# Mamba-2 mixer with FFN, one core: two weight loads per group placed behind transfers of turned squares, and the order of four other engines edited

## What was changed

SyncE's loop over steps is replaced by a written-out list. Most of its order is that of the loop; in the first unit (e = 0) the second weight tile of c6 is no longer loaded between the store and the load of the squares of c6, but between those of c7, and the first tile of c7 moves from there to a step later. The tile of c5 is loaded behind the decay of c6, and the four loads of `wo` are spread. On ACT, POOL and DVE some forty calls change place with a neighbour, and `skip` on POOL gets one more wait, for the `y` of the step before. TensorE's order is not edited.

```diff
 # SyncE, per group; before, from the loop, e = 0 (tiles by the step that uses them):
-    eac 2; decay 5; store 4; load_w c4; load_wo 0,1,2,3; load_blocks 4; load_w c5
-    eac 3; decay 6; store 5; load_w c6[0]; load_blocks 5
-           decay 7; store 6; load_w c6[1]; load_blocks 6
-    eac 5; decay (1,0); store 7; load_w c7[0]; load_blocks 7; load_group
-    eac 6; decay (1,1); load_w c7[1]
 # and after:
+                load_wo(g, 1, 1)
+                load_eac(sp, g, 0, 2)
+                load_decay(sp, g, 0, 5)
+                store_blocks(g, 0, 4)
+                load_w(g, STEP_TILES[0][4][0])
+                load_wo(g, 1, 0)
+                load_wo(g, 1, 2)
+                load_wo(g, 1, 3)
+                load_blocks(g, 0, 4)
+                load_decay(sp, g, 0, 6)
+                load_w(g, STEP_TILES[0][5][0])
+                load_eac(sp, g, 0, 3)
+                store_blocks(g, 0, 5)
+                load_w(g, STEP_TILES[0][6][0])
+                load_blocks(g, 0, 5)
+                load_decay(sp, g, 0, 7)
+                store_blocks(g, 0, 6)
+                load_blocks(g, 0, 6)
+                load_eac(sp, g, 0, 5)
+                load_decay(sp, g, 1, 0)
+                if not last:
+                    load_group(sp, g + 1)
+                store_blocks(g, 0, 7)
+                load_w(g, STEP_TILES[0][6][1])
+                load_blocks(g, 0, 7)
+                load_eac(sp, g, 0, 6)
+                load_decay(sp, g, 1, 1)
+                load_w(g, STEP_TILES[0][7][0])
+                load_w(g, STEP_TILES[0][7][1])
...
 # ACT, e = 0
-                drain_proj(g, STEP_TILES[0][3][0], (1,))
                 split_hi(g, STEP_TILES[0][5][0])
                 silus(g, [STEP_TILES[0][3][0]], (0,))
-                save_half(g, 2)
+                drain_proj(g, STEP_TILES[0][3][0], (1,))
                 high_gated(step(g, 0, 3))
                 squares(g, 0, 3)
+                drain_proj(g, STEP_TILES[0][4][0], (0,))
                 gaps(g, 0, 7)
-                drain_proj(g, STEP_TILES[0][4][0], (0,))
                 silus(g, [STEP_TILES[0][3][0]], (1,))
+                save_half(g, 2)
...
 # POOL
             def skip(g, e, c):
 
+                wait(pool, y_ready, step(g, e, c))
...
                 gate_y(g, 0, 3)
-                split_lo(g, STEP_TILES[0][5][0])
                 decayed_tokens(g, 0, 5)
                 if g:
                     inv_rms(g - 1, 7)
                 skip(g, 0, 4)
+                split_lo(g, STEP_TILES[0][5][0])
...
 # DVE, e = 0
                 tap(g, STEP_TILES[0][4][0], 0, 2)
-                tap(g, STEP_TILES[0][4][0], 0, 3)
                 total(g, 0, 4)
                 turn_blocks(g, 0, 7)
                 tap(g, STEP_TILES[0][4][0], 1, 1)
+                tap(g, STEP_TILES[0][4][0], 0, 3)
+                state_sum(g, 0, 4)
                 tap(g, STEP_TILES[0][4][0], 1, 2)
-                state_sum(g, 0, 4)
                 tap(g, STEP_TILES[0][4][0], 1, 3)
...
```

More of the change, by code:

```diff
@@ L82 @@
 assert PRE_ITEMS % BANKS == 0 and GRP_ITEMS % BANKS == 0 and GRP_W % 2 == 0
-WO_LOADS = {STEP_TILES[0][4][0].n: (0, 1), STEP_TILES[1][4][0].n: (1, 0)}
 def wait(eng, sem, value):
@@ L501, in _ @@
             load_decay(sp, 0, 0, 3)
[L503 to L516, removed]
+            load_w(0, LOOP_TILES[2])
+            load_w(0, LOOP_TILES[3])
             sp.wait_ge(toks_stored, 16)
@@ L522, in body @@
             def body(g, last):
[L523 to L557, removed]
@@ new lines, in body @@
+                load_decay(sp, g, 0, 4)
+                if g == 0:
+                    store_blocks(0, 0, 2)
+                    load_blocks(0, 0, 2)
+                store_blocks(g, 0, 3)
+                load_w(g, STEP_TILES[0][2][0])
+                load_blocks(g, 0, 3)
+                load_w(g, STEP_TILES[0][3][0])
+                if g == 0:
+                    sp.dma_start(acc[:, 0, :], x_tok[:, 0, :]).then_inc(acc_loaded, 16)
+                load_wo(g, 1, 1)
+                load_eac(sp, g, 0, 2)
@@ new lines, in body @@
+                load_decay(sp, g, 0, 5)
[7 more added lines that the diff above has]
+                load_w(g, STEP_TILES[0][5][0])
+                if g == 0:
+                    sp.dma_start(acc[:, 1, :], x_tok[:, 1, :]).then_inc(acc_loaded, 16)
+                load_eac(sp, g, 0, 3)
@@ new lines, in body @@
+                store_blocks(g, 0, 5)
+                load_w(g, STEP_TILES[0][6][0])
+                load_blocks(g, 0, 5)
+                if g == 0:
+                    sp.dma_start(acc[:, 2, :], x_tok[:, 2, :]).then_inc(acc_loaded, 16)
+                load_decay(sp, g, 0, 7)
+                store_blocks(g, 0, 6)
+                load_blocks(g, 0, 6)
+                if g == 0:
+                    sp.dma_start(acc[:, 3, :], x_tok[:, 3, :]).then_inc(acc_loaded, 16)
+                load_eac(sp, g, 0, 5)
@@ new lines, in body @@
+                load_decay(sp, g, 1, 0)
[4 more added lines that the diff above has]
+                load_blocks(g, 0, 7)
+                if g == 0:
+                    sp.dma_start(acc[:, 4, :], x_tok[:, 4, :]).then_inc(acc_loaded, 16)
+                load_eac(sp, g, 0, 6)
+                load_decay(sp, g, 1, 1)
+                load_w(g, STEP_TILES[0][7][0])
+                load_w(g, STEP_TILES[0][7][1])
@@ new lines, in body @@
+                if g == 0:
+                    sp.dma_start(acc[:, 5, :], x_tok[:, 5, :]).then_inc(acc_loaded, 16)
+                load_eac(sp, g, 0, 7)
+                load_decay(sp, g, 1, 2)
+                store_blocks(g, 1, 1)
+                load_blocks(g, 1, 1)
+                if g == 0:
+                    sp.dma_start(acc[:, 6, :], x_tok[:, 6, :]).then_inc(acc_loaded, 16)
+                load_decay(sp, g, 1, 3)
+                store_blocks(g, 1, 2)
+                load_w(g, STEP_TILES[1][1][0])
@@ new lines, in body @@
+                load_blocks(g, 1, 2)
+                if last:
+                    sp.wait_ge(dskip_done, carried(g, 0, 7))
+                    for dst, src in ((ffn_w_sb, ffn_w), (lora_a_sb, lora_a), (lora_b_sb, lora_b),
+                                     (bias_sb, bass.AP(tensor=ffn_bias.tensor, offset=0, ap=[[0, P], [1, HID]])),
+                                     (lw[:], lora_w)):
+                        sp.dma_start(dst, src).then_inc(ffn_loaded, 16)
+                load_w(g, STEP_TILES[1][1][1])
@@ new lines, in body @@
+                if g == 0:
+                    sp.dma_start(acc[:, 7, :], x_tok[:, 7, :]).then_inc(acc_loaded, 16)
+                if not last:
+                    load_channels(sp, 2 * g + 2, 0)
+                    load_unit(sp, 2 * g + 2, 0)
+                load_eac(sp, g, 1, 1)
+                load_decay(sp, g, 1, 4)
+                store_blocks(g, 1, 3)
+                if not last:
+                    load_w(g, STEP_TILES[1][1][2])
+                load_blocks(g, 1, 3)
+                if not last:
+                    load_w(g, STEP_TILES[1][2][0])
@@ new lines, in body @@
+                load_eac(sp, g, 1, 2)
+                load_decay(sp, g, 1, 5)
+                store_blocks(g, 1, 4)
+                if not last:
+                    load_w(g, STEP_TILES[1][3][0])
+                load_blocks(g, 1, 4)
+                if not last:
+                    load_w(g, STEP_TILES[1][4][0])
+                    load_wo(g + 1, 0, 0)
+                    load_wo(g + 1, 0, 1)
+                    load_wo(g + 1, 0, 2)
+                    load_wo(g + 1, 0, 3)
+                    load_w(g, STEP_TILES[1][5][0])
@@ new lines, in body @@
+                load_eac(sp, g, 1, 3)
+                load_decay(sp, g, 1, 6)
+                store_blocks(g, 1, 5)
+                if not last:
+                    load_w(g, STEP_TILES[1][5][1])
+                load_blocks(g, 1, 5)
+                load_decay(sp, g, 1, 7)
+                store_blocks(g, 1, 6)
+                if not last:
+                    load_w(g, STEP_TILES[1][6][0])
+                load_blocks(g, 1, 6)
+                load_eac(sp, g, 1, 5)
+                if not last:
+                    load_decay(sp, g + 1, 0, 0)
@@ new lines, in body @@
+                store_blocks(g, 1, 7)
+                if not last:
+                    load_w(g, STEP_TILES[1][6][1])
+                load_blocks(g, 1, 7)
+                load_eac(sp, g, 1, 6)
+                if not last:
+                    load_decay(sp, g + 1, 0, 1)
+                    load_w(g, STEP_TILES[1][7][0])
+                    load_w(g, STEP_TILES[1][7][1])
+                load_eac(sp, g, 1, 7)
+                if not last:
+                    load_decay(sp, g + 1, 0, 2)
+                    store_blocks(g + 1, 0, 1)
+                    load_blocks(g + 1, 0, 1)
+                    load_decay(sp, g + 1, 0, 3)
+                    store_blocks(g + 1, 0, 2)
+                    load_w(g + 1, STEP_TILES[0][1][0])
+                    load_blocks(g + 1, 0, 2)
```

(84 more changed lines are left out.)

## What the kernel has to compute

```python
x = L0_attn_x                                   # (2, 512, 512): batch, tokens, hidden
proj = einsum('bsd,ed->bse', x, in_proj_w)      # gate 8192 | h 8192, B 1024, C 1024 | dt 128
hBC = silu(causal_conv4(hBC) + conv_b)          # depthwise, 4 taps
hs, Bm, Cm = split(hBC)                         # 128 heads of 64, 8 groups with a state of 128
dt = clip(softplus(dt + dt_bias), 0, 100);  A = -exp(A_log)
# state-space scan in chunks of 128 tokens
L = exp(segsum(dt * A))
Y = (C B^T * L) @ (hs * dt)                     # within a chunk
  + exp(A_cum) * (C @ carried_state)            # from the chunks before
  + hs * D
g = Y * silu(gate)
g = g * rsqrt(mean(g * g over a group of 1024) + 1e-5) * norm_w
x = layernorm(x + g @ out_proj_w.T)
x = layernorm(x + x @ W.T + bias + lora(x))
```

## Where the time went without the edit

| | |
|---|---|
| time before, median of 3 | 1589.05 us (1588.38 to 1589.33) |
| the profiled execution: its own time, its span | 1593.81 us, 1592.0 us |
| granted TensorE clock, mean of the span | 0.989 |
| busy: PE, DVE, POOL, ACT | 1533.2 (96%), 1375.8 (86%), 1339.2 (84%), 1213.5 us (76%) |
| SyncE's queue waited at a weight load for GpSimd's `w_lo` | 57.5 us in 17 waits, longest 9.1 |
| SyncE's queue waited at a load of squares for the store to land | 73.8 us in 24 waits, longest 6.0 (these two from 500 to 880 us) |
| GpSimd waited at `scale_tokens` for the squares (`xdt <- x_tok_sb`) | 61.1 us in 27 waits, longest 3.9 |
| PE busy in 655 to 755, 755 to 855, 855 to 955, 955 to 1055 us | 95.42, 99.57, 97.59, 99.96 us of 100 |

### One profiled run, no edit

How to read it: one execution, slowest core, us unless ns; L and a number is a source line. 1 busy time by engine, 2 the same in 40 slices (tenths; PEclk the granted TensorE clock), 3 DMA queues, 4 the chain that set the end, 5 groups by cost and what they waited for, 6 DMA issues and landing times.

```text
span 1592.0 us, 27581 instructions
## 1 busy us (share of the span) xinstructions
PE 1533.2 (96%) x8664; PEld 1267.2 (80%) x8664; DVE 1375.8 (86%) x1878; ACT 1213.5 (76%) x2360; POOL 1339.2 (84%) x1124
## 2 busy tenths in 40 slices
PE   8899999999999999999999999999999999999988
PEld 6677888778887888878888788877888778887765
DVE  6687899788989889888898989998998889988787
ACT  5887867778778876868868887787877788687763
POOL 4488989888888988989798998889889897998874
PEclk9999999999999999999999999999999999999999
DMA  3754643545345543635436453454535444363521
GB/s 117 222 175 129 191 137 124 162 132 164 109 131 178 143 146 115 188 119 147 156 121 181 131 165 125 130 172 137 159 113 170 146 123 154 122 181 112 179 86 60
DMA packets 164192, 229.06 MB, mean 144 GB/s; under 512 B 25040, under 2 KB 86480, under 8 KB 163792
## 3 DMA queue, kind: packets, MB, share of 16 engines
q1 hardware_dynamic: 163040, 227.14, 46.3%
q10 hardware_dynamic: 1008, 0.17, 0.1%
HBM read 193.14 MB, written 34.08 MB: 143 GB/s over the span
## 4 chain that ended last, share of the span: by engine, by line
POOL 37%; PE 30%; issue 17%; DVE 7%; ACT 5%; DMA 2%; SPq 1%; POOLq 0%; ACTq 0%; DVEq 0%
PE proj L584 6%; PE proj L585 6%; PE proj L586 6%; POOL y L1361 5%; POOL xdt L1284 5%; POOL w_lo L1259 5%; POOL dh L1340 4%; POOL dh L1316 4%; POOL xd_lo L1302 3%; POOL xd_hi L1297 3%; POOL xd L1291 3%; DVE hs L1599 2%; PE p_st L642 2%; POOL state L1346 2%; POOL rs L1366 2%
## 5 line engine op out<-in xcount | busy, mean ns | idle before, releaser
L584 PE MATMUL proj<-x_hi,w_hi 128*128 128x512 f32 x1160 | 468.3, 404 | 7.3 <-DVE x_lo L1742 6.9
L586 PE MATMUL proj<-x_hi,w_lo 128*128 128x512 f32 x1160 | 455.4, 393 | 0.0
L585 PE MATMUL proj<-x_lo,w_hi 128*128 128x512 f32 x1160 | 455.4, 393 | 0.0
L1599 DVE SCALAR_TENSOR_TENSOR hs<-proj,uch,hs 128x511 f32<-128x511 f32 (+2 forms) x384 | 284.7, 743 | 48.1 <-ACT hs L868 41.8
L930 ACT ACTIVATE decay<-decay,tok 128x128 f32<-128x128 f32 x1024 | 312.3, 390 | 2.7 <-DMA decay<-acum_d 2.6
L1259 POOL TENSOR_TENSOR w_lo<-raw,w_hi 128x512 fp32r<-128x512 f32 x177 | 247.8, 1400 | 76.1 <-ACT w_hi L842 74.9
L584 PEld LDWEIGHTS proj<-x_hi,w_hi 128*128 128x128 f32 x1160 | 221.0, 191 | 51.4 <-issue 9.6
L586 PEld LDWEIGHTS proj<-x_hi,w_lo 128*128 128x128 f32 x1160 | 219.8, 190 | 47.6
L585 PEld LDWEIGHTS proj<-x_lo,w_hi 128*128 128x128 f32 x1160 | 220.8, 190 | 42.0
L1644 DVE TENSOR_TENSOR decay<-decay,cb 128x1024 f32<-128x1024 f32 x128 | 202.4, 1585 | 11.2 <-ACT decay L950 5.9
L1284 POOL TENSOR_TENSOR xdt<-x_tok_sb,dt_blk 128x512 f32<-128x512 f32 x112 | 140.9, 1258 | 77.7 <-DMA x_tok_sb<-turned_d 61.1
(11 more groups left out here) (142 smaller groups left out, 3040.9 us busy)
## 6 DMA issues: line engine op xcount, KB each, us to landing
decay<-acum_d SPq DMA_DIRECT2D x128, 512.0 KB, 4.6
raw<-w_t SPq DMA_DIRECT2D x177, 256.0 KB, 3.5
turned_d<-x_tok_sb SPq DMA_DIRECT2D x112, 256.0 KB, 4.3
x_tok_sb<-turned_d SPq DMA_DIRECT2D x448, 64.0 KB, 2.0
eac<-eacum_d SPq DMA_DIRECT2D x192, 128.0 KB, 3.1
wo_raw<-wo_t SPq DMA_DIRECT2D x64, 256.0 KB, 5.4
hs<-x_t SPq DMA_DIRECT2D x8, 256.0 KB, 5.3
acc<-x_tok SPq DMA_DIRECT2D x8, 256.0 KB, 3.4
```

The source lines that it names most:

```text
L584: nc.tensor.matmul(dst[:], w_hi[:, ws, k, :], x_hi[:, k, cols], start=(k == 0), stop=False)
L585: nc.tensor.matmul(dst[:], w_hi[:, ws, k, :], x_lo[:, k, cols], start=False, stop=False)
L586: mm = nc.tensor.matmul(dst[:], w_lo[:, ws, k, :], x_hi[:, k, cols], start=False, stop=(k == KC - 1))
L1599: nc.vector.scalar_tensor_tensor(out=dst[:, shift:], in0=src[:, :SEQ - shift], scalar=w, in1=dst[:, shift:], op0=ALU.mult, op1=ALU.add).th ...
```

## Timing with the edit

Faster: a run takes 2.2% less time than it did.

The kernel with the whole change took 1552.56 us (1551.03 to 1554.98, 4 runs), the kernel before 1588.72 us in the same comparison: ratio 0.9775 (95% interval 0.9758 to 0.9792), 36 us less. The profiled execution took 1554.98 us, its span is 1553.1 us and its mean granted clock 0.996, where it was 0.989.

A forecast was written before the change was run, and what follows sets the result against it. TensorE was taken to bound the kernel; 1.5 to 2 us from each hole, 10 to 14 us over the groups, less waits elsewhere, gave 9 us and 1580 us, 8 in 10 between 1566 and 1594.

The forecast's parts named there:

- What bounds the kernel: TensorE, busy 1533.2 of 1592.0 us; its order does not change, so the change can only fill its holes.
- What the hole costs: TensorE's stand once per group, in the first unit at c4: about 4 to 5 us with the clock dip, some 30 us in seven groups.
- How much of it goes: 1.5 to 2 us from each TensorE hole, 10 to 14 us over the groups, taken as 9 us.
- one tap fewer: On VectorE, one tap fewer stands ahead of the state update, 0.75 us.
- waits elsewhere: Part of the gain comes back, as GpSimd and VectorE, 84 and 86% busy, wait elsewhere; no separate size given.
- What feeds it: GpSimd waits 3.34 us for squares of c5; its late gate product delays ScalarE 4.56 us, then drains and taps before the state update.
- late squares of c6: In SyncE's queue, stored at 682.13, loaded at 690.05 behind a weight load; without it they could start 3.6 us earlier.
- slower store of the squares of c5: It took over 6 us behind the 512 KB decay load; moving that load should remove part of GpSimd's 3.34 us wait.
- The way to the other side: Later tiles and new waits move GpSimd's late chain into c6 and c7: new 1.5 us hole per group, 1600 us; slower 0.18.

## Looking back

### Why the prediction was right in its direction and wrong in its size

The change made the kernel 36 us faster, ratio 0.9775; the forecast was 1580 us, 9 us faster, with a range of 1566 to 1594 us, and 1552.56 us lies below it. Squares are the activations of one chunk (c0 to c7), turned by VectorE, stored to DRAM and loaded back by SyncE, and made into `xdt` by GpSimd; the hole is a stand of TensorE once a group, ahead of its first work of c5, where it waits for VectorE's state update of c4.

**What bounds the kernel: right.** TensorE was said to be the bound, with a hole in each group that the change could only fill. Its matmuls and their order are the same, and the whole gain of the spans, 38.9 us, is 28.6 us of its idle time and 10.3 us of its busy time, which the granted clock accounts for (0.989 before, 0.996 after). The clock followed the holes: in the stretch with 3.8 us of idle in ten it was 0.90, and without the hole it is 1.00. In the five groups with such a dip the busy time of this stretch fell by 10.3 us together.

**What the hole costs: right as an average, with some luck.** It was put at 4 to 5 us with the dip of the clock, in seven groups, mainly from one hole. The stretches that hold it lost 4.1 us on average over eight groups, but no group is near that: five lost 5.2 to 6.4 us, the hole looked at among them with 5.2, and three lost 0.9 to 1.9.

**How much of it goes: wrong, and this is the step that failed.** The prediction let the shorter waits and the one tap fewer take 1.5 to 2 us from each hole of 4 to 5, in seven groups, 10 to 14 us, then took off a part for waits elsewhere and came to 9. Nearly all of the hole went, in eight groups, 32.9 us in all: TensorE's idle time in these stretches fell from 22.9 to 0.8 us. Nothing came back within the groups, which became shorter by 7.0 us (the first), 4.5 us on average (the next six, 1.2 to 7.2) and 6.8 us (the last); only the start became 2.1 us longer.

**What feeds it: the right chain, with the weights the wrong way round.** The chain was said to run from GpSimd's late squares over its gate product and ScalarE to the state update, and the trace of the group looked at has it so. The prediction named the late squares of c6, held behind a weight load, first and with 3.6 us, and the slower store of the squares of c5 as a share of a wait of 3.34 us. The main cause of the measured gain is that the squares of c5 arrive in time: GpSimd's mean wait for them fell from 2.72 us to nothing, and the mean idle time of TensorE in the hole from 2.69 to 0.11 us. With one decay load of 512 KB moved out from in front of their store, and nothing else changed, the kernel before took 1568.87 us against 1593.95 us (ratio 0.9848). With the store put ahead of the loads and the decay left behind `eac`, it took 1565.81 us against 1591.74 us (0.9836), so it was the store that mattered and not an earlier decay: the decay of c6 arrived no sooner there than before. With the two weight tiles of c6 and c7 moved alone, as the change moves them, the squares of c6 came 3.6 us sooner and the kernel took 1592.17 us against 1593.95 us (0.9994, interval 0.9974 to 1.0015): nothing.

The reading that would have told it: in the kernel before, in the group looked at (group 3), VectorE had turned the squares of c5 at 666.4 us. SyncE was still busy with the loads of the squares of c4 and a weight tile until 670.1 us, stood in front of an `eac` load until GpSimd had freed its buffer at 671.5 us, and then `eac`, 512 KB of decay and the store went out together. The store was issued at 673.3 us and the loads, which wait for it, at 679.8 us. In GpSimd's order `xd_hi` and `xd_lo` of c4 and the gate product of c3 stand behind `xdt` of c5, and ScalarE's drain and VectorE's taps behind that, which is why a wait of 3.3 us for the squares of c5 delays the state update of c4. The prediction saw the 3.3 us, and treated them as one of several small terms; they were nearly the whole hole of 3.8 us.

The change shortens mainly the store's own way and not the stand before it. From the end of the turn to the store it was 6.9 us and is 6.4 us, from the store to the loads that wait for it 5.3 us and now 3.8 us (means; in the group looked at 6.5 us behind the decay, and 3.6 us with the decay load alone moved away). From the end of their turn until they had been loaded back, the squares of c5 took 15.9 us before, 13.9 us with the decay load alone moved, 14.0 us with the store first and 13.5 us after: 2 us less were enough for most of the gain. The Trainium skill (DMA: Bandwidth & Descriptors, "Two DMAs through the same engine are not ordered") has it that the descriptors of one queue on one DMA engine start in order. The 6.5 us behind the decay and 3.6 us without it fit that; these runs do not part it from a mere sharing of bandwidth.

**The edits on ACT, POOL and DVE: missed as an interaction.** The prediction counted one tap fewer on VectorE, 0.75 us a hole, and no other gain of them. With the new orders of these engines alone the kernel took 1595.93 us against 1593.95 us (1.0011): the hole of c5 was mostly gone and another had come, since GpSimd now splits the tile of c5 just ahead of `xdt` of c6 while SyncE lets no squares of c6 pass before that split. With SyncE's new order alone it took 1565.39 us (0.9828). With both but the two tiles put back it took 1587.13 us against 1591.74 us (0.9971), and with everything 1552.56 us against 1588.72 us (0.9775). So the tile moves are worth nothing in the old orders and 31 us in the new ones (0.9971 less 0.9775, of 1589 us), and the new orders bring their 8 us (0.9828 less 0.9775) only with the tiles moved. Of the 31 us some 23 (0.9971 less 0.9828) only undo what the new orders break when the tiles stay early.

| ratio to the kernel before | old orders of ACT, POOL, DVE | new orders |
|---|---|---|
| SyncE as before | 1 | 1.0011 |
| SyncE new, tiles in the old place | not tried (the decay load alone: 0.9848) | 0.9971 |
| SyncE as before, tiles moved | 0.9994 | not tried |
| SyncE new | 0.9828 | 0.9775 |

**The way to the other side: did not come.** It was that the later tiles and the new waits give a new hole of 1.5 us a group in c6 and c7, and 1600 us. From the output product of c6 to that of c7 TensorE was idle for 0.25 us a group before and for 0.01 after, and no wait for a weight tile stands among its waits. A new hole did appear, 3.8 and 3.7 us of idle a group from the product of c4 to that of c6, but in the two kernels that keep the tiles early under the new orders, and not from loading them late.

What stays open: which of the some forty edits on ACT, POOL and DVE bring the last 8 us was not tried. The traces show only where they lie: in SyncE's new order alone GpSimd still waits 1.4 and 3.3 us ahead of `xdt` of c4 and c5 in the second unit, and with all edits 0.1 and 0.8 us, and TensorE's idle in unit 0 falls from 1.4 to 0.6 us a group.

### What to carry to other kernels

In a queue that one engine works off in order, look behind each wait for a transfer whose data have long been ready, and ask what a consumer loses by it: here squares ready at 666.4 us were stored at 673.3 us, and issuing the store ahead of loads that were not yet wanted gave 1.6% with one call moved. What stands right ahead of the transfer counts too: one load of 512 KB taken away from there gave 1.5%. When a hole of the bounding engine is fed by a wait of about its own size, take first the case in which the whole hole goes with the wait, and measure it in every repeat, the first and the last too: here it cost 5.2 to 6.4 us in five groups and 0.9 to 1.9 us in three. Edits on several engines that share buffers are to be priced together: here two tile loads, worth nothing when moved alone, were worth 31 us once GpSimd's order had changed.

### What the runs showed of the hardware

- In the group looked at, the 256 KB store of the squares of c5 took 3.6 us to its dependent loads with 256 KB of `eac` ahead of it, and 6.5 us with 512 KB of decay between the two; the means over six groups are 4.1 and 5.3 us. With the store first, the delay passed to what comes behind: the loads of the squares took 6.4 us to land and not 3.8 (means).
- After large holes the granted clock fell, and this cost time on top of the hole. In the kernel before, the stretches of 15 to 17 us with 3.1 to 4.0 us of idle had a mean granted clock of 0.78 to 0.89, which is full clock (2.4 GHz) with a time at half of it (1.2 GHz); the stretches with 1.3 to 1.6 us of idle stayed at 1.00. With the tiles put back it was 0.80 in ten microseconds with 3.0 us of idle that followed on ten with 1.5. Between the kernels before and after it came to 10.3 us of busy time beside 28.6 us of idle time.
